# New instruction orders for a pipelined attention and expert layer, and one more wait ahead of its bias loads

## The edit

The numbers in `parts`, `needs` and `also` change, a dependency of `ke` on the load before it is added, and all strings in `ORDER` (six bodies, four engines; one string of GpSimd, `"ba"`, stays) are replaced by others with the same parts in another sequence. ScalarE waits, ahead of every load of `E`, until the load before it has landed. The steps, their operations, tiles and engines stay. Shown are the numbers, the wait, and of the strings those of the loop.

```diff
 def parts(s):
+    slower = 1.08 if s[0] in TAIL else 1.02
+    return [(e, d * slower if e == "pe" else d) for e, d in parts_at_full_clock(s)]
+
+
+def parts_at_full_clock(s):
...
-        adds = [("pool", 1.18)] * (s[3] == 1) + [("dve", .62)] * (s[3] > 1)
+        adds = [("pool", 1.28)] * (s[3] == 1) + [("dve", .62)] * (s[3] > 1)
...
-        return [("pool", 2.85) if s[3] and stage == "B" else ("dve", 1.25), ("dve", 1.21)]
+        return [("pool", 2.85) if s[3] and stage == "B" else ("dve", 1.6), ("dve", 1.21)]
...
     elif k == "g":
         half = s[2] * 4 + s[3]
         return [(("Q", "r", s[3]), 0), (("W", "wb"), 0)] + [
-            (("A", "kw", (half - 1) // 4, (half - 1) % 4 // 2), 4.3)] * (s[3] % 2 == 0 and half > 0)
+            (("A", "kw", (half - 1) // 4, (half - 1) % 4 // 2), 5.6)] * (s[3] % 2 == 0 and half > 0)
...
     elif k == "kw":
         t, h = s[2:]
-        return [(g_step(t, 2 * h + 1), 0)] + [(("A", "ke", t - 1, h), 5.0)] * (t > 0)
+        return [(g_step(t, 2 * h + 1), 0)] + [(("A", "ke", t - 1, h), 5.3)] * (t > 0)
     elif k == "ke":
         t, h = s[2:]
-        return [(("A", "kw", t, h), 4.3)] + [(("A", "s", (t - 1) * HP + 4 * h + 3), 0)] * (t > 0)
+        n = [(("A", "kw", t, h), 5.6)] + [(("A", "s", (t - 1) * HP + 4 * h + 3), 0)] * (t > 0)
+        return n + [(("A", "ke", t - 1 + h, 1 - h), 5.3)] * (t + h > 0)
...
         if e >= 4:
-            return [((maker(stage, s[2], e - 4), "bc", s[2], e - 4), 3.3)]
-        return [((stage, "gt"), 6.0)]
+            return [((maker(stage, s[2], e - 4), "bc", s[2], e - 4), 3.8)]
+        return [((stage, "gt"), 7.2)]
...
     elif k == "ln" and stage == "Q":
-        return [(("Q", "xl"), 3.2)]
+        return [(("Q", "xl"), 4.0)]
...
     "loop": {
         "pe": (
-            "opqopoqpopq2o2p2qoqpqco2pdpdqodpqodeoqopqep2oq2poqaepeopq2f2brs4ftftf4t2fuf3vf2v2gf2vg4vg3vwhxiehiev"
-            "2jhijijvijevyhiv2evkjvbvihjivjejihikjijelhojipqjopieoqpopqhojqpikqo2bp2qeiqopjhjiqo2pqeo2pjohqpkpq2p"
-            "eiboqpqopqopqijrs2is2lhtjitjt2ejuhiv2jiv2evikwvhjxijhjiv2ijkvihljvyjiv3mjivhv2ijkijij2nkl"
+            "opqopopoqpq2o2p2oq2op2ocpq2dqoadopdo2dqpepqeqopbpopoq2e2pq2f2s2fsrfsft2f2tftfuf3v3f4gvwvgxg2vg4hv2eh"
+            "vieijhviyjijvjveivhvevkivbjihjij2eihjikopeiqhjlopqo2jiepqphiojqpbqoekiojohip2qoqpjeoipqpj2qophqikopo"
+            "qebopqpopqioqpq2jihs2rs2tljtijt2ejuhivev2jiv2kwihjxijv2jihvivjkivj2hylv2iv2mjivhivjkijij2nkl"
         ),
         "dve": (
-            "rar3jrkr2lr2m3r2mrbs3tst2ctd2efguwv2hxvhvyv2n2zABnCnDnvnvEovnvnviv4n2von2rcdpnr3ndrefgor3hn2hrir3crd"
-            "n2defrgrornhnhicd2s2etfstgspt2n2hohiuwnv2xnvyv2n2zvAnoBnCDvEvpv2n2v2ov2nvnvror2qpr"
+            "rar2jr2kr2brlrm2r2m2rs2tsct2sdtdefguwv3xyvhvzABvCn2Dvn2vEvnvnhvovn2viv3n2ron2cdr2drefrgpn2r3hn2hior2"
+            "cnr2dndefgor3nh2nircd2efs2tsgtspt2n2h2iounwvnvxyv3nznAvBonCvDnvEv2pvnvnv2ovn2vror2pqr"
         ),
...
                     elif k == "ke":
                         t, h = s[2:]
                         act.wait_ge(bias_out.sem, bias_out.at(b, (t, h)))
+                        act.wait_ge(bias_in.sem, bias_in.before(b, (t, h)))
                         act.wait_ge(probs.sem, probs.at(b if t else b - 1, (t - 1) % NT * HP + 4 * h + 3))
```

More of the change, by code:

```diff
@@ L266, in parts @@
     if k == "ob":
-        adds = [("pool", 1.18)] if s[3] else []
+        adds = [("pool", 1.28)] if s[3] else []
         if s[3] == NE // EG - 1:
@@ L307, in parts @@
     if k == "bv":
-        return [("pool", 2.85) if s[3] or stage == "B" else ("dve", 1.25), ("dve", 1.21)] + [("dve", .3)] * s[3]
+        return [("pool", 2.85) if s[3] or stage == "B" else ("dve", 1.6), ("dve", 1.21)] + [("dve", .3)] * s[3]
     assert k == "br"
@@ L335, in needs @@
         t, p = divmod(s[2], HP)
-        return [(("A", "ss", s[2] // 2), 0), (("A", "ke", t, p // 4), 5.0)]
+        return [(("A", "ss", s[2] // 2), 0), (("A", "ke", t, p // 4), 5.3)]
     elif k == "kw":
         t, h = s[2:]
-        return [(g_step(t, 2 * h + 1), 0)] + [(("A", "ke", t - 1, h), 5.0)] * (t > 0)
+        return [(g_step(t, 2 * h + 1), 0)] + [(("A", "ke", t - 1, h), 5.3)] * (t > 0)
     elif k == "ke":
         t, h = s[2:]
-        return [(("A", "kw", t, h), 4.3)] + [(("A", "s", (t - 1) * HP + 4 * h + 3), 0)] * (t > 0)
+        n = [(("A", "kw", t, h), 5.6)] + [(("A", "s", (t - 1) * HP + 4 * h + 3), 0)] * (t > 0)
+        return n + [(("A", "ke", t - 1 + h, 1 - h), 5.3)] * (t + h > 0)
     elif k == "xl":
@@ L421, in also @@
     if s[1] == "bc" and n == 0 and s[3] < AHEAD:
-        return [(ends(x, *slot_last(s[3])), 3.3) for x in befores(s[0])]
+        return [(ends(x, *slot_last(s[3])), 3.8) for x in befores(s[0])]
     if s[1] == "bc" and n == 1 and s[3] >= 4:
@@ L469 @@
         "pe": (
-            "a2bac4d4e16f8gdhgdhighi2hdihgdihjihghidihghjidhgkihidighdhjighihdi2ghjhidhgkihidihghidjhgihi2ghjhihg"
-            "kihi2gh2ijhihi2jk"
+            "a2bac4d4e15fef7gdhghdihgihidghidhjighihidhigijhdhigkhihdigdhijigh2idighjhdihgkihi2dhghidjhighi2ghjhi"
+            "hgkihi2hghijhihi2jk"
         ),
         "dve": (
-            "baca2da2e2ae2a3f7gf3gf2afhfagf2a2f2gfaf3hgf2af2gf2afhfgf2a2gh"
+            "baca3dae2ae2a3f2afaf5gf2gfafaf2hgf4gf4hgf4gf2afhfagf2a2gah"
         ),
         "act": (
-            "baca3d2ad2e2fae2fgh16i8jegkjefkjkj2kejgkjefklkjkjejkgkljefkjkgej2kefklj2kjkegjkjlkefkj2kjekgkjelfkjk"
-            "jgjkjklkj2kjkjkjklkl"
+            "ba3ca2d4e2fe2fgah15ihi7gjekjefjkjkjkegjkeflkj2kjkekgj2lkefjkjkjegkefklj2kjkegjkjlkefkj2kjgek2jeflkjk"
+            "j2gkjklkj2kjk2j2klkl"
         ),
@@ L485 @@
         "pe": (
-            "klab4c2mc2d16e8fcfgcghfghghchgfgcihfgh2gchgfgihchgfjhgcgfhcghihgfghchgfgihcgfjhghchgfghcighfghfhg2ih"
-            "gfjhgh2fg2ihghgh2ij"
+            "kab4c4ld15ede7fcgfcgmhfgh2ghgcfchgighfgh2cgfigchghfjhgchfgcghihgfghchfgigchfghjhgchfgcghighfghfhg2ih"
+            "gfjhgh2gfghighgh2ij"
         ),
         "dve": (
-            "hijabklcmd2nd2ope6fe4fe2qege2fe3feqeqe2gfe5fe2gefe2fgq"
+            "hiabcd4jklmnoe2pe4feqeq2e2fe4gfe4fe3gefe5fe2gefe2fgq"
         ),
         "act": (
-            "albc4d2emfd2neg16h8fidijdeji2jijifdj2deki2jijfdijikjdejoi2jdfjidejikijfjidijikjdeji3jdfj2idkiej2i2fj"
-            "ijkjijioijijijkjoko"
+            "ablc4d2ed2fgeg14hgh2mh5idfjidejni2jijdifjdeoijkjijidifjikjdeijijfdijdejikij2fdi2jkjdeiji2jdifjijdeki"
+            "joji2fjijkji2jioj2i2jkjko"
         ),
         "pool": (
-            "bcad4"
+            "bacd4"
         ),
@@ L501 @@
         "pe": (
-            "klkmklmkl2klm2klmamk2b2lmkblbmlkmkc2lmklmlmklkc2kmd9ld4lkmdld2meme4oe3onfo2cgfhgcgfhgchpghfp2hpcgiqh"
-            "gfhrgr2gchrfhgir2crgfjhgrhchgfsrcghrihgfrghcrghfr2ighcgrfhjrghctgfhcghighfgh2fgighugfjhgh2gfgh2gigh2"
-            "ij"
+            "klkmlmk3l3kmlmam2kb2lmkbkbl2cmkclkmlkm2kl2mc2kld6kd3lmd4md2emedeklme4noeofopcgfchgoghfghphgcphfpcigq"
+            "fghrghrcghfrgihcr2fgrhjrgchgfhrcrgihgfhghschgfgrihcrgrhjfghrcrgfhr2gcihthgfgh2gfghihgfjughfhg2highgh"
+            "2ij"
         ),
         "dve": (
-            "h3ah2bhcdhdhd2h4i2jejeie2jie2jfe2ke2ml2fleleleglenlfel2ele2lofelel3e2glpqeferste2feue2gefe2h4fg"
+            "h3ahbhchdhdhd2h4ije2ie2ijiejefje2ke2l2fe2ml2e2l2gnlefele2olfe2lgle2l3efel2pqe2rfesetuge3feh2fh2g"
         ),
         "act": (
-            "al4bl2c3lcld2lel2d2g9flg2eg4fghmh7o2nipdijoidjep2jioijidpqjqfq2jdkierji2jfdji2kjdeji2jidjfijdekijsij"
-            "djifikjdjei2jdfijidjikej2i2tfjijkjiuijij2i2jkjl4k"
+            "al4bl2c4ldldel3fd2g6lg4eg5h2ghfmh5onpiqdjioidjeijpjio2pqjfdpiq2dekjirijijfdijkjdei2jijdfji2dejkijiji"
+            "dfj2kidejsijidjifijdekij2i2jfjikjtijui2jijijkjl2kl2"
         ),
         "pool": (
-            "b2ab10c2fc2dcdec3d2egc3d2ced2eb4"
+            "b2ab10cfc3dcdced2ec3dgdcec2d2eb4"
         ),
@@ L518 @@
         "pe": (
-            "opopqoqopaqpqopo2pqocp2odq2dpqdoqdpeqobpoqeopqpo2p2oqe2q2pqf3sf3sf3sfrsf5g2tftg6t2huiehjveviv2hivjiv"
-            "jejhv2eikv2ibwjihjievjvjhivkvijejvivlhxij2eihibjekjihiehj2i2kjiej2lbihyjeihjeikjihij2hikijihljimj2hi"
-            "2kjijij2nkl"
+            "o2popqpqoqpqo2paqpocqpqd2opopod2oqbeqpeqpoqpqopopoe2qpfof3qf2qpqf3sfsf2sf2rgf2sg6tghteit2hueijv2ivhj"
+            "v2ivej2ihvevkjibjihijejihv2ikjevihwljviejhivbjiejkvjhvi2j2iehvikj2iexlbhij2eihiejkijhij2ihijykihljij"
+            "mjihijkijij2nkl"
         ),
         "dve": (
-            "rar2bjr2krlr2m2rm2r3sctdsdefgst2hsthn2iunwvnv2n2v3on2vxv3yn2cdvondevfvnvgv2pn2hzohniABncn2d2efCgnohn"
-            "hiDpEn2oncnd2efngnon2rh2npinron2orprq"
+            "ar2bjr2kr2lrm3r2mr3cd2setstfsghsthitn4uwv3nvnv2on2v2xn2cond2enfgyvpn2vh2nivonvcvdnvdefngvon2vh2izApn"
+            "2codn2dBeCn2fDogEn2hnphinon2r4opq"
         ),
         "act": (
-            "dp2ap3efpfpfpgpfp2ghbpg2ihqj2sj5tj2scj3sj3kurtjkskt2k3uk2u2ilvgmlghml2m2igl3mgnhmblm2ilglmlwnmgchmlm"
-            "lgmilmlbgnhl2mimglcm2lnmghlxbmilgmyl2mghnlmcmlilmlmnml2molpmlmlmnmpnp2"
```

(45 more changed lines are left out.)

## The program it belongs to

```python
x = x + attn_a(layernorm(x))   # 16 heads of 64, window of 128 tokens, learned position bias per query
x = x + ffn(layernorm(x))      # 16 gated experts give q, k, v; causal attention; 16 experts give the output
x = x + attn_b(layernorm(x))   # 16 heads of 8, rotary; the 16 heads of one token attend to each other
x = x + ffn(layernorm(x))      # the same expert layer again

# attn_a
logits = einsum('bhtd,bhpd->bhtp', Q, K) / sqrt(dq) + bias + einsum('bhtn,ntp->bhtp', R, D)
A = einsum('bhtp,bhpd->bhtd', softmax(logits), V)
# ffn
q = einsum('btc,ech,bte->bth', h, q_proj, rw)   # k and v likewise, rw are the gates
out = einsum('bth,ehc,bte->btc', softmax(causal(q k)) @ v, o_proj, rw)
```

## The kernel as it stood

| | |
|---|---|
| time, median of 3 runs | 3698.43 us (3691.18 to 3700.2) |
| profiled execution | 3709.31 us, span 3707.5 us |
| PE busy | 3310.2 us, 89% of the span |
| DVE, ACT, POOL busy | 2391.3, 2050.9, 2023.4 us (64%, 55%, 55%) |
| mean granted clock | 0.955 of full speed |

### Profiler output for the unedited kernel

The page is one execution under the profiler, slowest core; times in us unless marked ns, Lnnn a source line. Parts: engine busy times, 40 slices in busy tenths (PEclk is TensorE's granted clock), DMA queues, the critical chain, the costliest instruction groups (busy, mean ns, idle before and its releaser), DMA issues. The chain is left out here.

```text
span 3707.5 us, 67333 instructions
## 1 busy us (share of the span) xinstructions
PE 3310.2 (89%) x18823; PEld 2015.6 (54%) x18823; DVE 2391.3 (64%) x6471; ACT 2050.9 (55%) x5273; POOL 2023.4 (55%) x1880
## 2 busy tenths in 40 slices
PE   5799998999999999999999999999998999977677
PEld 3565756564655656465565646556564655633233
DVE  2533665675657667566766756676675667798884
ACT  4576564655555565555556555555655545544345
POOL 0001354564757556475755657565565756666556
PEclk8889998999999999999999999999999999999799
DMA  6243333322424332242423324242332424221111
GB/s 163 82 146 91 118 97 97 103 87 91 127 73 132 94 104 87 90 126 76 132 89 99 95 92 126 76 132 86 102 95 88 129 77 126 84 64 46 44 48 58
DMA packets 257996, 359.02 MB, mean 97 GB/s; under 512 B 23577, under 2 KB 172442, under 8 KB 240922
## 3 DMA queue, kind: packets, MB, share of 16 engines
q10 hardware_dynamic: 176280, 209.80, 18.0%
q1 hardware_dynamic: 81282, 144.18, 13.7%
HBM read 279.47 MB, written 74.45 MB: 95 GB/s over the span
## 5 line engine op out<-in xcount | busy, mean ns | idle before, releaser
L1784 PE MATMUL bank_X<-FPT,wf 128*128 128x512 f16 x4176 | 996.2, 388 | 62.4 <-POOL FPT L1169 42.4
L1169 POOL TENSOR_TENSOR FPT<-xs,FPT 128x512 f16<-128x512 f32 x464 | 561.0, 1220 | 585.9 <-ACT FPT L1229 585.4
L1784 PEld LDWEIGHTS bank_X<-FPT,wf 128*128 128x128 f16 x4176 | 407.5, 100 | 555.1 <-issue 99.2
L1184 POOL TENSOR_TENSOR xs<-xs 128x512 f32<-128x512 f32 x324 | 417.4, 1288 | 360.4 <-DVE xs L1681 345.3
L1229 ACT ACTIVATE FPT<-xs 128x512 f16<-128x512 f32 x464 | 286.8, 626 | 545.2 <-DVE xs L1669 311.6
L1341 ACT ACTIVATE L<-L,nmx 128x256 f32<-128x256 f32 (+1 forms) x1024 | 480.2, 472 | 75.6 <-DVE nmx L1628 64.5
L1875 PE MATMUL bank_OV<-V,PT 128*128 128x64 f32 x3584 | 479.7, 277 | 37.1 <-ACT PT L1229 33.7
L1875 PEld LDWEIGHTS bank_OV<-V,PT 128*128 128x128 f32 x3584 | 466.7, 198 | 84.5 <-ACT PT L1229 41.6
L1628 DVE CUSTOM_DVE_ANT_0 L<-bank_S,E 128x256 f32<-128x256 f32 (+1 forms) x1024 | 348.7, 386 | 209.1 <-PE bank_S L1854 161.4
L1669 DVE TENSOR_TENSOR xs<-xs,bank_X 128x512 f32<-128x512 f32 x464 | 307.4, 680 | 267.6 <-DMA xs<-routing 222.6
L1229 ACT ACTIVATE PT<-bank_TP 128x512 f32<-128x512 f32 (+1 forms) x512 | 274.6, 536 | 232.4 <-PE bank_TP L1864 229.4
(11 more groups left out here) (289 smaller groups left out, 5275.8 us busy)
## 6 DMA issues: line engine op xcount, KB each, us to landing
E<-bias_scratch ACTq DMA_DIRECT2D x128, 1024.0 KB, 4.9
xs<-routing SPq DMA_DIRECT2D x464, 256.0 KB, 3.4
bias_scratch<-G ACTq DMA_DIRECT2D x128, 512.0 KB, 4.7
QT<-routing SPq DMA_DIRECT2D x48, 256.0 KB, 3.2
res_a<-in_L_attn_a_X ACTq DMA_DIRECT2D x15, 256.0 KB, 3.8
out<-res_z ACTq DMA_DIRECT2D x13, 256.0 KB, 4.4
bias_scratch<-E SPq DMA_DIRECT2D x2, 1024.0 KB, 7.4
routing<-rwT SPq DMA_DIRECT2D x29, 32.0 KB, 2.3
```

The costliest lines, as they stand in the source:

```text
L1169: v.tensor_tensor(out=xparts[:, e % 4, 1], in0=xs[:, e % 4], in1=xparts[:, e % 4, 0], op=ALU.subtract).then_inc(lo_pool[lane].sem, 1)
L1184: v.tensor_tensor(out=to, in0=to, in1=xs[:, part_of(t, q)], op=ALU.add).then_inc(out_adds[g]["pool"].sem, 1)
L1784: last = mm(to, w(i), xv(j), start=start and n == 0, stop=stop and n == 2)
```

## Measured

The edit hardly moved the run time (+0.41%).

| | before | after |
|---|---|---|
| time, median of 16 runs | 3695.64 us | 3712.53 us |
| ratio to before, 95% interval | | 1.0041 [1.0030, 1.0052] |
| profiled execution | 3709.31 us, span 3707.5 us | 3709.82 us, span 3708.0 us |

The two traces have the same span, although the kernels differ by 16.9 us: the profiled execution of before took 13.7 us more than its median, that of after 2.7 us less.

What follows compares the result with a forecast made beforehand. TensorE was taken to bound the kernel almost throughout. Half of 6.4 us of waits goes and a third of that returns: about 2.1 us per iteration, 25 over 12; 3,698 less 25 is 3,673 us, range 3,632 to 3,706.

Steps and rivals of the forecast that it cites:

- TensorE bounds the loop, so only its idle time of 14.8 us per iteration can move: Steady loop: TensorE's work has nothing left to give at granted clock 0.98; only idle time, about 14.8 us per iteration, moves.
- The added wait of ScalarE is nearly free: Ahead of each bias load: the wait should cost nearly nothing, as the load before it is then several microseconds old.
- Half of the two waits goes: Loop: of 3.6 us (GpSimd's low halves) and 2.8 us (ScalarE's probabilities copy) per iteration, half of the 6.4 us goes.
- A third of what goes comes back as other waits: Loop: a third of the time saved on the two waits returns elsewhere, leaving about 2.1 us gained per iteration.
- the sum: Whole kernel: about 2.1 us per iteration, 25 us over 12, taken from 3,698 us, gives 3,673 us.
- Nothing from the first four bodies and the tail: Outside the loop: no gain taken, though TensorE idles 105 us in the last 407 us, paced by VectorE and GpSimd chains.
- The other side: Loop: new sequence avoids the two waits but opens another of 3 us per iteration, near 3,725 us; chance of slower 0.17.
- the new numbers fit the trace better: Loop waits: old numbers misfit the trace, where a weighted-row load lands after 3.4 us, a bias store after 4.7, not 4.3.

## Looking back

### Why the prediction was wrong

The prediction was 3,673 us, faster by 25 us; measured were 3,712.53 us, slower by 16.9 us, a ratio of 1.0041 [1.0030, 1.0052].

**The main cause is the new sequences of the loop: they leave TensorE waiting longer in every iteration.** Put into the old kernel alone, they gave a ratio of 1.0043 [1.0026, 1.0060]; with the old loop put back and everything else new, it was 0.9994 [0.9984, 1.0004]. In the traces TensorE's idle time in the steady stretch of the loop, from 820 to 2,900 us, rose from 147.8 to 165.0 us, and one iteration went from 217.2 to 218.1 us.

Step by step:

- *TensorE bounds the loop, so only its idle time of 14.8 us per iteration can move.* Half right. Idle time moved, the wrong way. But busy time can move too: with one GpSimd part of the changed loop moved (a layer-norm part, behind the low halves of three weighted expert inputs), idle time stayed nearly the same, 165.0 and 162.1 us, and the ratio was 0.9978 [0.9966, 0.9991], while the time at a granted clock of 0.50 in that stretch went from some 86 to 43 us. The mean granted clock of 0.98 before, which holds some 98 us at 0.50, had been read as nothing left to gain. The iteration, too, was reckoned as 207 us from the count of repeated waits; it takes 217 us.
- *The added wait of ScalarE is nearly free.* Right: alone it gave 0.9999 [0.9987, 1.0010].
- *Half of the two waits goes, for GpSimd's low halves of the weighted expert inputs and for ScalarE's copy of the probabilities.* Right for the second: 25.0 us became 3.7 us. Wrong for the first, which grew from 52.3 us (36.1 named and reckoned with, 16.2 with no releaser seen) to 70.7 us. Together they went from 77.3 to 74.4 us, so almost nothing went.
- *A third of what goes comes back as other waits.* **With the step before, this is where the sum failed**: it gave a gain of 2.1 us per iteration, and idle time rose by 1.8 us. Against the 2.9 us that went, the rest of TensorE's idle time grew by 20.1 us. From 820 to 2,900 us the wait for the expert layer's probabilities grew from 3.4 to 15.1 us, one for softmax steps of VectorE from 9.0 to 14.0 us, and one of 8.7 us for ScalarE's copies of V is new.
- *Nothing from the first four bodies and the tail.* Right within the interval: all that is new outside the loop comes to 0.9994 [0.9984, 1.0004].
- *The other side: another wait of 3 us in each iteration, 3,725 us.* This is what happened in kind, as several waits that grew by some 0.5 to 2 us each instead of one of 3.

Behind the sum stood the belief that the new numbers fit the trace better, and so give a better sequence. How the new strings were made from them is not on record. Some numbers moved away from the medians of before: 4.3 became 5.6 us for a bias store that landed after 4.7 us, and 3.3 became 3.8 us for a weighted-row load that landed after 3.4 us; whether that matters was not tried. And the traces show what one number per operation leaves out. How long a VectorE operation took depended on what GpSimd ran at that moment: gate operations of 64 elements per partition took 0.22 us elsewhere, but one that started inside a GpSimd operation of 1.27 us took 1.11 us, and one inside an operation of 2.80 us took 2.72 us. The half of the rotary layer's product that runs on VectorE is given 1.6 us instead of 1.25 us; in the trace before it took 1.20 to 2.33 us. A sequence made from such numbers can set up other overlaps than those that were measured. VectorE's busy time in the stretch rose from 1,374.91 to 1,392.25 us with no more instructions. No number stands for the turn of the loop, where in the iterations read VectorE stood still for 3.5 to 4.5 us with no wait that the profile shows.

What is shown, and what is not: that the loop's sequences make the loss is shown from both sides; the four strings, one for each engine, were not put in singly. That one of the new waits carries part of it is supported by one run: with VectorE's half of the product moved behind two reciprocals of the expert layer's softmax, 1.0041 became 1.0013 [0.9998, 1.0027], though idle time fell by only 5.0 us in that stretch. For the wait of 1.2 us behind the gate operations it stays open: moving a group of them behind the softmax steps, on top of that, took it out and opened one of 3.09 us, and the ratio was 1.0049 [1.0031, 1.0066]. That GpSimd's operations stretch VectorE's is read from the traces; no run took that overlap away by itself.

### What to carry to other kernels

Durations read from a trace hold for the overlaps of that trace, and a new fixed order brings others: after a refit, look first for operations whose duration changed, then for waits that repeat in every iteration, for these multiply by the count of the loop. Compare two traces by the period of the steady state, or by the work done in an equal stretch of it, not by their spans, when the effect is smaller than the scatter of single executions. Read the granted clock beside the idle time: here a mean of 0.98 over 2,080 us held some 98 us at half clock, and the move that gained most gained there. And try one-part moves on the chip before a whole refit: here one moved part was worth 0.6% of the time, and another made it worse by 0.4%.

### What was not expected of the hardware

- A VectorE operation of 64 elements per partition took 2.72 us instead of 0.22 us when it started 0.16 us after a GpSimd operation of 2.80 us; it ended 0.08 us behind that one.
- Which engine started first decided who paid: the rotary product's half on VectorE took 1.21 us and GpSimd's 3.33 us when VectorE started first, and 2.07 and 2.35 us when GpSimd did.
- As changed, TensorE waited 3.97 us at the head of the iteration read, and behind that its granted clock was 0.50 for 3.4 us; it fell at this place in each of ten iterations. With one GpSimd part moved, waits of 0.44 and 1.14 us stood there, and the clock kept 1.00 in all ten. Between 820 and 2,900 us idle time differed by only 2.9 us, the time at 0.50 by some 43 us.
- At the turn of the loop VectorE stood still for 3.49 us, and for 4.46 us in the trace before, with no wait that the profile shows; no run here shows what it waited for.
